# Four graph layers on one adjacency matrix: from the first convolution on, GpSimd issues the stores and moves of x that ScalarE issued

### What does this kernel compute?

```python
def reference(x, adj, ...):            # x 4096x128, adj 4096x4096, float32
    # L0: k-nearest-neighbour smoothing (SMOOTH, search, KNN in the kernel)
    x = layernorm(x + L0(x, adj, W1, b1, W2, b2))
    # L1: two graph convolutions (GCN1, GCN2)
    h = relu(adj @ (x @ W1) + b1)
    x = layernorm(x + relu(adj @ (h @ W2) + b2))
    # L2: hyperbolic layer (HYPER)
    XW = mobius_matvec(W, x); gamma = 2 / max(1 - |XW|^2, eps)
    two_mean = (adj @ (gamma * XW)) / clamp_abs(adj @ (gamma - 1))
    x = layernorm(x + expmap0(relu(logmap0(scale(two_mean, adj)))))
    # L3: normalised adjacency (NORMED), d = 1/sqrt(rowsum(adj) + eps)
    x = layernorm(x + (d[:, None] * (adj + I) * d[None, :]) @ (x @ weight))
    return x
```

### What was edited?

The four places in the passes GCN1 to NORMED in which ScalarE waited for the new x and issued its stores and moves are removed. GpSimd, which has no other work after the gathers of the KNN pass, waits for the same events and issues the same transfers from its own queue. Each transfer now counts up a semaphore of its own, `out_x`; GpSimd waits for it and only then counts up `x_moved` and `x_stored`, on which the other engines wait as before. In GCN2 and HYPER both counts go up when both transfers of the panel have landed. The store and move of the KNN pass, the loads of the residual (`load_x`) and all arithmetic stay as they were. On ScalarE the wait for `y_up` ahead of the square in GCN2 stays.

```diff
 @block.gpsimd   (behind the gathers)
+            out_x = flag("out_x")
+            def store_x(s, p, dst):
+                pool.wait_ge(flag(f"y_up{s}"), KT * (p + 1))
+                pool.dma_start(dst[place(s, p)], t2[:, :]).then_inc(out_x, 16)
+            def move_x(s, block, src):
+                pool.dma_start(xf[BUF[s]][:, block * KT:(block + 1) * KT, :], rows(src[:, :])).then_inc(out_x, 16)
+            for p in range(PANELS):
+                pool.wait_ge(flag("gcn1_x"), p + 1)
+                move_x(GCN2, place(GCN1, p), t2)
+                pool.wait_ge(out_x, 16 * (p + 1))
+                pool.sem_inc(x_moved[GCN2], 16)
+            for p in range(PANELS):
+                store_x(GCN2, p, x_dram[HYPER])
+                pool.wait_ge(flag("gcn2_g"), p + 1)
+                pool.wait_ge(flag(f"new_x{GCN2}"), p + 1)
+                move_x(HYPER, place(GCN2, p), t1)
+                pool.wait_ge(out_x, 16 * (PANELS + 2 * (p + 1)))
+                pool.sem_inc(x_moved[HYPER], 16)
+                pool.sem_inc(x_stored[GCN2], 16)
+            for p in range(PANELS):
+                store_x(HYPER, p, x_dram[NORMED])
+                pool.wait_ge(flag(f"new_x{HYPER}"), p + 1)
+                move_x(NORMED, place(HYPER, p), t0)
+                pool.wait_ge(out_x, 16 * (3 * PANELS + 2 * (p + 1)))
+                pool.sem_inc(x_moved[NORMED], 16)
+                pool.sem_inc(x_stored[HYPER], 16)
+            for p in range(PANELS):
+                store_x(NORMED, p, out)
+                pool.wait_ge(out_x, 16 * (5 * PANELS + p + 1))
+                pool.sem_inc(x_stored[NORMED], 16)
 @block.scalar, finish(s, p, q)
 GCN1 q == 9
                         act.activation(t2[:, :], e1, ACT.Copy).then_inc(flag("gcn1_x"), 1)
-                        act.wait_ge(flag("gcn1_x"), p + 1)
-                        move_x(GCN2, place(s, p), t2)
 GCN2 q == 6
                         act.wait_ge(flag(f"y_up{s}"), KT * (p + 1))
-                        store_x(s, p)
                         act.activation(t1[:, :], t2[:, :], ACT.Square).then_inc(flag("gcn2_x_sq"), 1)
-                    if q == 13:
-                        act.wait_ge(flag("gcn2_g"), p + 1)
-                        act.wait_ge(flag(f"new_x{s}"), p + 1)
-                        move_x(HYPER, place(s, p), t1)
 HYPER
-                    if q == 11:
-                        store_x(s, p)
-                        act.wait_ge(flag(f"new_x{s}"), p + 1)
-                        move_x(NORMED, place(s, p), t0)
 NORMED
-                    if q == 9:
-                        store_x(s, p)
```

More of the change, by code:

```diff
@@ L93 @@
     KNN: {"pe": {4: (4,), 5: (6,)}, "act": {0: (0,), 5: (5,), 7: (9, 10)}, "dve": {0: (0, 1, 2, 3), 6: (8,), 7: (9, 10)}},
-    GCN2: {"pe": {1: (2,), 5: (6,), 6: (8,)}, "act": {0: (0, 1, 5), 6: (6, 7, 8), 7: (9,), 8: (10, 11), 9: (12, 13)},
+    GCN2: {"pe": {1: (2,), 5: (6,), 6: (8,)}, "act": {0: (0, 1, 5), 6: (6, 7, 8), 7: (9,), 8: (10, 11), 9: (12,)},
            "dve": {0: (4, 5), 6: (6, 7), 7: (9, 10), 8: (11,), 9: (12, 13)}},
-    HYPER: {"pe": {1: (2,), 5: (6,)}, "act": {0: (0, 1, 4, 5, 6), 6: (7,), 7: (8,), 8: (9, 10, 11)},
+    HYPER: {"pe": {1: (2,), 5: (6,)}, "act": {0: (0, 1, 4, 5, 6), 6: (7,), 7: (8,), 8: (9, 10)},
             "dve": {0: (4, 5, 6), 6: (7,), 7: (8,), 8: (9, 10, 11)}},
@@ L531, in store_x @@
                 act.wait_ge(flag(f"y_up{s}"), KT * (p + 1))
-                dst = out if s == NORMED else x_dram[{KNN: GCN2, GCN2: HYPER, HYPER: NORMED}[s]]
-                act.dma_start(dst[bass.ds(place(s, p), 1)].rearrange("o p n -> (o p) n"), t2[:, :]).then_inc(x_stored[s], 16)
+                act.dma_start(x_dram[GCN2][bass.ds(place(s, p), 1)].rearrange("o p n -> (o p) n"), t2[:, :])\
+                   .then_inc(x_stored[s], 16)
             def move_x(s, block, src):
```

### What did one profiled run look like?

The page is one execution under the profiler, slowest core; times in us unless marked ns, Lnnn a source line. Parts: engine busy times, 40 slices in busy tenths (PEclk is TensorE's granted clock), DMA queues, the critical chain, the costliest instruction groups (busy, mean ns, idle before and its releaser), DMA issues.

```text
span 1604.2 us, 17649 instructions
## 1 busy us (share of the span) xinstructions
PE 1481.4 (92%) x5928; PEld 1028.8 (64%) x5928; DVE 1211.2 (76%) x1520; ACT 740.1 (46%) x564; POOL 293.3 (18%) x326
## 2 busy tenths in 40 slices
PE   0658999989999998999999999999999999999996
PEld 0324456756666655555768888877777677767775
DVE  6888747848999985554977786787867888787776
ACT  0000026636656652221447665666646657354443
POOL 0000000016656627777600000000000000000000
PEclk9979999999999999999999999999999999999999
DMA  9997787748898889899789996999979898699992
GB/s 381 421 414 284 282 281 274 290 195 325 335 357 332 360 325 368 326 376 381 264 333 366 373 369 260 391 356 353 373 278 366 333 347 352 255 365 356 347 370 89
DMA packets 84566, 529.60 MB, mean 330 GB/s; under 512 B 12513, under 2 KB 17633, under 8 KB 29857
## 3 DMA queue, kind: packets, MB, share of 16 engines
q1 hardware_dynamic: 61488, 480.28, 76.8%
q10 hardware_dynamic: 14960, 36.18, 6.0%
q0 software_dynamic: 8064, 12.47, 2.6%
HBM read 440.80 MB, written 75.50 MB: 322 GB/s over the span
## 4 chain that ended last, share of the span: by engine, by line
PE 47%; DVE 8%; issue 4%; ACT 2%; POOL 1%; DMA 1%; DVEq 0%; ACTq 0%
PE ps L1247 22%; PE ps L1253 11%; PE ps L1238 10%; DVE low L775 3%; PE ps L1200 2%; ACT high L512 2%; POOL gathered L485 1%; PE ps L1219 1%; DVE t L802 1%; DMA xh<-t 1%; DVE stats L788 1%; PE ps L1205 0%; DVE t L923 0%; PE ps L1194 0%; PE ps L1343 0%
## 5 line engine op out<-in xcount | busy, mean ns | idle before, releaser
L775 DVE TENSOR_TENSOR low<-raw,high 128x2048 fp32r<-128x2048 f32 x225 | 505.7, 2289 | 141.7 <-ACT high L512 139.1
L512 ACT ACTIVATE high<-raw 128x2048 fp32r<-128x2048 f32 x225 | 422.7, 1909 | 131.9 <-PE ps L1253 61.2
L1247 PE MATMUL ps<-high,xh 128*128 128x512 f32 x964 | 309.8, 403 | 4.6 <-ACT high L512 3.7
L1247 PE MATMUL ps<-high,xl 128*128 128x512 f32 x964 | 297.7, 390 | 0.0
L1238 PE MATMUL ps<-raw,xh 128*128 128x512 f32 x632 | 278.6, 595 | 1.1 <-ACT scores L717 1.1
L1253 PE MATMUL ps<-low,xh 128*128 128x512 f32 x964 | 260.4, 392 | 15.3 <-DVE low L775 15.3
L1253 PEld LDWEIGHTS ps<-low,xh 128*128 128x128 f32 x964 | 180.6, 188 | 57.5 <-DVE low L775 20.6
L1247 PEld LDWEIGHTS ps<-high,xh 128*128 128x128 f32 x964 | 179.1, 188 | 54.0 <-issue 13.2
L1238 PEld LDWEIGHTS ps<-raw,xh 128*128 128x128 f32 x632 | 120.1, 191 | 138.2 <-issue 134.6
L1247 PEld LDWEIGHTS ps<-high,xl 128*128 128x128 f32 x964 | 181.0, 188 | 38.2
L717 ACT ACTIVATE scores<-ps 128x1024 f32<-128x1024 f32 x128 | 128.8, 1025 | 84.1 <-PE ps L1424 68.4
(11 more groups left out here) (192 smaller groups left out, 1266.2 us busy)
## 6 DMA issues: line engine op xcount, KB each, us to landing
raw<-at SPq DMA_DIRECT2D x388, 1024.0 KB, 6.2
score_rows<-scores SPq DMA_DIRECT2D x31, 2048.0 KB, 6.6
xh<-t ACTq DMA_DIRECT2D x24, 512.0 KB, 8.2
raw_held<-at SPq DMA_DIRECT2D x8, 1024.0 KB, 13.1
xr<-x_in ACTq DMA_DIRECT2D x12, 512.0 KB, 8.5
x_after<-t ACTq DMA_DIRECT2D x12, 512.0 KB, 6.8
xr<-x_after ACTq DMA_DIRECT2D x12, 512.0 KB, 6.8
scaled_rows<-t ACTq DMA_DIRECT2D x4, 512.0 KB, 7.9
```

Source lines behind the costliest of these rows:

```text
L512: act.activation(high[:, q % HI], raw[:, slot_of(s, q)], ACT.Copy).then_inc(hi_ready, 1)
L775: TT(low[:, slot], raw[:, slot], high[:, q % HI].bitcast(F32), ALU.subtract).then_inc(lo_ready, 1)
L1247: mm(acc(p, i * BANK, BANK), x_part[:, at_tile + j, :], chunk(high[:, q % HI, j], i), start=(q, j) == (0, 0) and x_part is xh[b], stop=False)
```

### What were the times without the change?

| | |
|---|---|
| time, median of 3 (lowest to highest) | 1606.69 us (1606.58 to 1606.7) |
| the profiled execution: time, span | 1606.02 us, 1604.2 us |
| granted TensorE clock, mean | 0.985 |
| TensorE matmul busy | 1481.4 us (92%) |
| VectorE busy | 1211.2 us (76%) |
| ScalarE busy | 740.1 us (46%) |
| GpSimd busy | 293.3 us (18%), all of it in the first half of the span |
| the 16 DMA engines | q1 (matrix) 76.8%, q10 (ScalarE's queue) 6.0%, q0 (GpSimd's queue) 2.6% |

### What was expected?

The prediction took the kernel as bound by TensorE from the first convolution on. HYPER's gain, the later last move and the later last store summed to -1.8 + 1 + 1 = +0.2 us: 1606.9 us, between 1604.6 and 1609.8 us.

### What happened to the run time?

The kernel needs nearly the same time, 0.49% more.

The kernel after takes 1613.18 us (median; 1612.8 to 1617.48) against 1606.63 us of the kernel before beside it. The ratio is 1.0049, with a 95% interval of 1.0034 to 1.0065: slower by 5.5 to 10.4 us. The profiled execution took 1613.04 us with a span of 1611.2 us, 7.0 us over the span before.

A forecast was written before the change was run, and what follows sets the result against it.

The forecast's parts named there:

- The store of the result costs 1 us more from GpSimd: End of the span: the result's last store, issued at 1601.18 us, lands about 1 us later from GpSimd; +1 us.
- HYPER gains 0.6 us in each of three panels: Second to fourth HYPER panels: TensorE trades most of its high-part wait for a low-part one; about 0.6 us each, 1.8 us.
- The last move of HYPER comes 1 us later, and TensorE waits for it: Before piece 12 of NORMED: TensorE's wait of 0.91 us for HYPER's last move grows by about 1 us.
- The strongest way to a loss: GCN2 and HYPER: GpSimd's transfers share DMA engines worse, last blocks 2 to 3 us late, TensorE waits; about 1611 us.

### Why was the prediction wrong?

The main cause of the loss is GpSimd's drain at the end of the program. The change made GpSimd issue the last store and wait for its landing, so its drain, 4.65 us, begins only then, and all engines wait for it at the closing barrier. In the kernel before GpSimd was through in mid-run and ScalarE came last, with a drain of 8 ns. With the stores of the result alone put back on ScalarE, and the other 20 transfers left on GpSimd, the time was that of the kernel before (1606.61 us, ratio 0.9999, 0.9984 to 1.0013). And a drain that comes last costs its length whatever issued the store: with all transfers left on ScalarE and GpSimd only made to come last, the end came 5.7 us after the issue of the last store instead of 3.0, with a drain of 2.68 us; in the kernel after it comes 7.8 us after.

**"The store of the result costs 1 us more from GpSimd": the step that failed.** The prediction took the landing of the last store for the end of the span and sized only the issue and the transfer. These came out smaller than said: about 0.26 us for the issue (it starts 0.29 instead of 0.03 us behind VectorE's last instruction), 0.3 us for the landing (2.6 to 2.9 us). What lies behind the landing was not asked: the span ended 4.8 us later after the issue than before, 0.3 us by landing and some 4.5 us by the drain. Nothing on the page names a drain; only the view by source line does, and the kernel before showed it already, GpSimd's drain from 770.9 us on, off the path.

The Trainium skill, page "DMA: Bandwidth & Descriptors", section "Latency and other measured facts", puts the first byte of a transfer at about 1 us when GpSimd issues it and about 0.6 us when the hardware generator does (ScalarE's queue is a hardware one: the profile lists q10 as hardware_dynamic). The trace agrees in sign: 2.9 against 2.6 us from issue to landing.

**"HYPER gains 0.6 us in each of three panels": right in mechanism, too large.** ScalarE's stop of 6.48 us disappeared, and the wait of TensorE turned from one for the high part into one for the low part, as forecast. But the panels gained 0.18, 0.38 and 0.39 us, 0.95 us in all instead of 1.8. VectorE's idle 0.59 us before its low part was taken as all gain; from its multiplication for the new x to the low part it saved only 0.47 us in the last of the three (3.92 to 3.45 us) and 0.48 us in the first (3.94 to 3.46 us), and the multiplication itself came 0.08 and 0.30 us later against TensorE than before.

**"The last move of HYPER comes 1 us later, and TensorE waits for it": right.** The wait before piece 12 of NORMED went from 0.91 to 1.72 us, +0.8 us. The move landed 9.1 us after its issue before and 9.6 after, each time about 0.1 us ahead of that piece's first matmul. Four profiles in which GpSimd issues this move show a wait of 1.16 to 1.72 us, four in which ScalarE does at most 0.94 us. It cancels the gain of HYPER, so the part of the change that ScalarE was to profit from is worth nothing in sum.

**The strongest way to a loss was put in the wrong place.** It was said that slower sharing of the DMA engines would make TensorE wait at two borders, to 1611 us. In the kernel after, the border from GCN2 to HYPER shows no wait at all (with the stores of the result put back on ScalarE it showed 0.39 us), and the one from HYPER to NORMED has the 0.8 us above. A loss of that size came, but 4.5 us of it behind the last landing.

**Not foreseen: 1.7 us of clock.** In the profile of the kernel after the granted clock was 0.84 from 820 to 830 us, where the kernel before had 1.00, and 32 matmuls took 15.43 instead of 13.74 us. That is 50 us ahead of the first transfer that GpSimd took over. The fall came in both profiles of the kernel after, but also in two kernels that issue the moves and stores of x from ScalarE as before (GpSimd only made to come last; 64 early transfers added), and not in three others, two of which issue the moves from GpSimd. So the change is neither needed for it nor enough; whether it makes it likelier stays open, and 1.7 of the 7.0 us of span must not be put down to the change as shown.

### What carries over to other kernels?

Look at which engine meets the closing barrier last, and at the length of its drain, before you give the last store to another queue: an engine that only issues DMAs looks free and may be the most expensive one to end on, as GpSimd was here (a drain of 4.65 us against ScalarE's 8 ns). Here the remedy is to let ScalarE keep the last stores, so that GpSimd drains in mid-run. And moving a wait away from one engine is worth only what the next one in line was idle: here 0.95 us, which the later arrival of the last move took back.

### What did the runs show of the hardware?

GpSimd's drain grows with the number of direct transfers it has issued in the program, however long ago they landed. All these kernels have the same 252 indirect transfers:

| kernel | direct transfers of GpSimd | drain, us | 2.68 + 0.082 x number |
|---|---|---|---|
| GpSimd only comes last | 0 | 2.68 | 2.68 |
| the four stores of the result alone | 4 | 3.01 | 3.01 |
| all moved transfers but these | 20 | 4.32 | 4.32 |
| the kernel after | 24 | 4.65 (twice) | 4.65 |
| 64 early transfers | 64 | 7.91 | 7.93 |

The first four values gave the line; the fifth was forecast from it. The transfers were of 512 KB in the middle rows and of 64 KB in the last, so it is the number that counts, not the bytes. Nor is it the packets: the 24 transfers of the kernel after had 3456 in queue q0 and the 64 had 2048. What the 2.68 us consist of, whether the indirect transfers have a share in it, and what the drain does for each transfer was not tried; at 0.082 us each the 252 indirect ones alone would make 20.7 us, so they do not count like direct ones. The line is for drains that begin behind the last landing of GpSimd's own transfers. Two began earlier and are longer: 5.26 us where the drain did not wait for the last store, and 27.40 us in the kernel before, where it began while the gathers were still being issued and ended 6.4 us after the last of them, a tail that no run explains. The drains of SyncE (7 ns), TensorE (2.02 us) and VectorE (2.07 us) in the kernel before were over ahead of the last landing.
